# Carrying token number and share in the routed rows, direct scatter of results, and a rewritten quantised feed-forward in a vision-transformer kernel

**Profiler page.** One profiled execution on the slowest core, in us unless ns is written; L12 is line 12 of the kernel. 1 busy time (PEld: TensorE's weight loads), 2 busy tenths in 40 slices (PEclk: granted clock), 3 DMA queues, 4 the chain that ended last, 5 costly groups with the idle time before them and its releaser, 6 DMA issues. The chain is left out here.

```text
span 1081.5 us, 16674 instructions
## 1 busy us (share of the span) xinstructions
PE 865.6 (80%) x5986; PEld 607.6 (56%) x5987; DVE 445.0 (41%) x872; ACT 378.7 (35%) x832; POOL 206.9 (19%) x254
## 2 busy tenths in 40 slices
PE   7788888999883059999568668998998899865992
PEld 5456655777663037777337344765676566543771
DVE  3257746666526002222148664463004566520001
ACT  2446533443330013232112442544241455412330
POOL 3530003543300501111332011240000000011113
PEclk9879999888865569999758766999999899976995
DMA  9100000000009931111113004700000111101102
GB/s 328 35 2 1 2 1 2 1 1 1 1 3 235 293 79 48 47 47 47 44 40 99 1 1 98 166 2 22 4 1 1 55 47 47 47 12 42 36 23 70
DMA packets 37010, 54.91 MB, mean 51 GB/s; under 512 B 4396, under 2 KB 30156, under 8 KB 36848
## 3 DMA queue, kind: packets, MB, share of 16 engines
q1 hardware_dynamic: 25488, 39.63, 13.4%
q0 software_dynamic: 4608, 9.35, 2.9%
q10 hardware_dynamic: 6848, 5.02, 1.7%
HBM read 43.17 MB, written 10.82 MB: 50 GB/s over the span
## 5 line engine op out<-in xcount | busy, mean ns | idle before, releaser
L1680 PE MATMUL banks<-moe_wu,moe_xf 96*128 x256 | 92.2, 505 | 1.3 <-issue 0.8
L588 PE MATMUL banks<-x,a_wqkv 96*96 96x272 f32 x288 | 81.8, 429 | 5.3 <-PEq L79 5.3
L1680 PEld LDWEIGHTS banks<-moe_wu,moe_xf 96*128 96x128 f32 x256 | 47.6, 195 | 31.4 <-issue 4.9
L134 ACT ACTIVATE ln_sq<-x 96x544 f32<-96x544 f32 x32 | 21.0, 656 | 126.2 <-DVE x L126 126.1
L588 PEld LDWEIGHTS banks<-x,a_wqkv 96*96 96x96 f32 x288 | 49.9, 180 | 26.2 <-issue 13.5
L1939 DVE TENSOR_TENSOR moe_hid<-banks,moe_gs 128x384 f32<-128x384 f32 x32 | 17.9, 558 | 112.2 <-PE banks L1680 112.2
L876 ACT ACTIVATE a_vt<-banks 102x384 f32<-102x384 f32 x96 | 42.4, 488 | 47.5 <-PE banks L663 46.7
L663 PE MATMUL banks<-con,a_vx 96*102 96x96 f32 x384 | 45.5, 264 | 8.3 <-ACT a_vt L876 5.5
L142 PE MATMUL banks<-ln_sq,con 96*96 96x272 f32 x128 | 43.1, 467 | 11.0 <-ACT ln_rs L150 6.7
L1664 PE MATMUL banks<-con,moe_xs 128*96 128x128 f32 x64 | 12.7, 281 | 45.6 <-DMA moe_xs<-x_slots 45.1
L120 PE MATMUL banks<-h,con 96*96 96x272 f32 x128 | 41.7, 455 | 8.6 <-DVE x L126 3.9
(11 more groups left out here) (378 smaller groups left out, 1818.4 us busy)
## 6 DMA issues: line engine op xcount, KB each, us to landing
moe_wu<-in_moe_up SPq DMA_DIRECT2D x16, 576.0 KB, 15.7
f_w<-in_f_e SPq DMA_DIRECT2D x10, 576.0 KB, 14.8
moe_wd<-in_moe_down SPq DMA_DIRECT2D x16, 288.0 KB, 16.3
patch_px<-in_patches SPq DMA_DIRECT2D x4, 768.0 KB, 9.2
x_slots<-slots_zeros SPq DMA_DIRECT2D x1, 3072.0 KB, 19.9
moe_xs<-x_slots ACTq DMA_DIRECT2D x32, 96.0 KB, 1.9
y_slots<-moe_ys POOLq DMA_DIRECT2D x32, 96.0 KB, 1.9
f_wu<-in_f_up SPq DMA_DIRECT2D x4, 582.0 KB
```

Of the source, the lines that this page charges most:

```text
L134: nc.scalar.activation(env.sq[:, c % 2], chunk(self.x, c), ACT.Square).then_inc(self.squared, 1)
L588: last = nc.tensor.matmul(ps[2 + m][0:HD, 0:CW], wqkv[:, a, j * D + m * HD:j * D + (m + 1) * HD], chunk(x, c)[:, a], start=a == 0, stop=a ...
L1680: last = nc.tensor.matmul(ps[2 + 2 * p + u][:, 0:BW], xf[0:KU[a], p, a], wu[0:KU[a], bass.ds(e, 1), a, u * BW:(u + 1) * BW].rearrange("p e ...
```

**Old kernel.**

| | before |
|---|---|
| median of 3 runs | 1089.39 us (1085.34 to 1089.59) |
| profiled execution, its own time | 1083.69 us |
| its span | 1081.5 us, mean granted TensorE clock 0.86 |
| PE / PE weight load busy | 865.6 (80%) / 607.6 (56%) us |
| DVE / ACT / POOL busy | 445.0 (41%) / 378.7 (35%) / 206.9 (19%) us |
| DMA | 54.91 MB, mean 51 GB/s |
| L0 routed stage | 323 to 571 us of the span |
| L1 quantised stage | 610 to 664 us |
| L3 routed stage and output | 955 to 1081.5 us |

**Reference program.**

```python
# L0: 16 experts, top 2, FF = 384
probs = softmax(x2d @ w_router); vals, idx = top_k(probs, 2); vals = vals / sum(vals)
out = sum_e combine[:, e] * ((silu(gate_e) * up_e) @ w_down[e])      # gate_e, up_e = split(x2d @ w_gate_up[e])
# L1: 4-bit quantised, H = 768
xq = round(clip(x / mean(alpha_a1), -8, 7));  wq = round(clip(w / alpha_w, -8, 7))
h = gelu(xq @ wq1 * s1 + b1);  h = clip(h, -10, 10);  y = round(clip(h / mean(alpha_a2), -8, 7)) @ wq2 * s2 + b2
# L3: 4 experts, top 1, H = 768, with biases; each layer adds to the residual h
y = gelu(x @ W1[e] + b1[e]) @ W2[e] + b2[e],  e = argmax(x @ Wg + bg)
```

**Modification.** Routed stages: the token rows that are scattered carry more columns (token number and share in L0, 194 wide; token number and residual row in L3, 385 wide), in two `x_slots` tensors that are both zeroed at the start. When a tile has been loaded, VectorE takes its row numbers and its shares (or residual plus bias) from it, multiplies (or adds) them as the result leaves PSUM, and GpSimd scatters the result straight to its token's row, in L0 to `y_rows`, in L3 to the kernel's output. L0 then reads the rows back with ten plain DMAs on two queues, and TensorE turns and sums the two choices in PSUM; L3 has no part behind its last scatter, but turns the residual to token rows at its start. In L0 twelve of the 16 experts load at the start and four after the first two tiles came in, the shares come from the top-8 values, running sums are scans, and products on constants stand where TensorE would be idle. Quantised stage: three passes per half chunk instead of four per chunk, the two input passes that follow a scaling on ScalarE, bias added to the residual ahead of time on ScalarE, scale and addition in one VectorE operation from PSUM, and the down product and norm ordered anew. Cut to its core:

```diff
...
-    def load(self, sp):
-        for e in range(self.E):
+    def load(self, sp, some=None):
+        for e in some or range(self.E):
             sp.dma_start(self.wu[:, e], self.dram["up"][e]).then_inc(self.w_in[e], 16)
             sp.dma_start(self.wd[:, e], self.dram["down"][e].rearrange("(j p) f -> p j f", p=128)).then_inc(self.w_in[e], 16)
...
-            sp.dma_start(env.x_slots.rearrange("(t p) f -> p t f", p=128), zero[:, None, :].broadcast_to([128, MOE_TILES, D]))\
-                .then_inc(env.slots_zero, 16)
+            for slots, tiles, width in ((env.x_slots["moe"], MOE_TILES, D + 2), (env.x_slots["f3"], TOP1_TILES, 2 * D + 1)):
+                sp.dma_start(slots.rearrange("(t p) f -> p t f", p=128), zero[:, None, 0:width].broadcast_to([128, tiles, width]))\
+                    .then_inc(env.slots_zero, 16)
             for weights in ahead:
                 weights.load(sp)
-            sp.wait_ge(env.slots_zero, 16)
+            sp.wait_ge(env.slots_zero, 32)
...
         slot = sb("slot", [RT, K, NR], U32)
-        share = sb("share", [RT, 2, NR])
-        xtok = sb("xtok", [RT, NR, D])
-        xs = sb("xs", [RT, 2, D])
+        WIDTH = D + 2 if top2 else 2 * D + 1
+        xtok = sb("xtok", [RT, K, NR, WIDTH])
+        xs = sb("xs", [RT, 2, WIDTH])
+        back = sb("back", [RT, TL], U32)
...
+        yb = [xtok[:, k, :, 0:D] for k in range(K)]
...
+        x_slots, y_rows, AT = env.x_slots[name], env.y_rows if top2 else out, TL * RT
...
+        def read_back(eng, k):
+            for b in range(-(-NR // 2)):
+                t, n = 2 * b, min(2, NR - 2 * b)
+                at = AT + k * T + t * RT
+                if rows(t) == RT:
+                    eng.dma_start(yb[k][:, t:t + n], y_rows[at:at + n * RT, :].rearrange("(t p) d -> p t d", p=RT)).then_inc(y_back[b], 16)
+                else:
+                    eng.dma_start(yb[k][0:LAST, t], y_rows[at:at + LAST, :]).then_inc(y_back[b], 16)
+
         @block.sync
         def _(sp):
+            FIRST = 12
             if load_experts:
-                experts.load(sp)
-
-            for e in range(E):
+                experts.load(sp, range(FIRST))
+            for e in range(min(E, FIRST)):
                 sp.wait_ge(w_in[e], 32)
                 sp.sem_inc(w_ready, 1)
+            if load_experts:
+                for p in range(2):
+                    sp.wait_ge(x_in[p], 16)
+                experts.load(sp, range(FIRST, E))
+            for e in range(FIRST, E):
+                sp.wait_ge(w_in[e], 32)
+                sp.sem_inc(w_ready, 1)
+            for p in range(2):
+                sp.wait_ge(y_out[p], 16 * (TL // 2))
+            if norm_out:
+                read_back(sp, 0)
...
+            for t in range(0 if top2 else NR):
+                if t % 2 == 0:
+                    pe.wait_ge(xt_moved, t // 2 + 1)
+                for a in range(2):
+                    o = (t % 2) * D + a * HD
+                    last = nc.tensor.transpose(ps[1 + t // 2][0:rows(t), o:o + HD], env.h[:, a, t * RT:t * RT + rows(t)], env.ident[0:HD, 0:HD])
...
-            def norm_steps(t):
-                for part, c in sorted(norm_at.get(t, [])):
-                    (ln.mean, ln.var)[part](pe, c)
+            def turn_out(t):
+                pe.wait_ge(y_back[t // 2], 32)
+                if t >= 4:
+                    pe.wait_ge(added, t - 3)
+                n = rows(t)
+                for a in range(2):
+                    for k in range(K):
+                        last = nc.tensor.matmul(ps[2 + t % 4][0:HD, a * RT:a * RT + n], yb[k][0:n, t, a * HD:(a + 1) * HD], env.ident[0:n, 0:n],
+                                                start=k == 0, stop=k == K - 1)
+                last.then_inc(out_turned, 1)
...
-            for t in range(NR):
-                if top2:
-                    pe.wait_ge(weighed, t + 1)
-                else:
-                    pe.wait_ge(y_back[t], 16)
-                if t >= 4:
-                    pe.wait_ge(added, t - 3)
-                for a in range(2):
-                    last = nc.tensor.transpose(ps[2 + t % 4][0:HD, a * RT:a * RT + rows(t)], yb[0][0:rows(t), t, a * HD:(a + 1) * HD],
-                                               env.ident[0:rows(t), 0:rows(t)])
-                last.then_inc(out_turned, 1)
-                norm_steps(t)
-            norm_steps(NR)
-            norm_steps(NR + 1)
+            if norm_out:
+                env.idle_products(6, 3)
+                for t in range(5):
+                    turn_out(t)
+                ln.mean(pe, 0)
+                turn_out(5)
+                turn_out(6)
+                ln.mean(pe, 1)
+                ln.var(pe, 0)
+                turn_out(7)
+                turn_out(8)
+                ln.mean(pe, 2)
+                ln.var(pe, 1)
+                ln.mean(pe, 3)
+                ln.var(pe, 2)
+                env.idle_products(1, 3)
+                ln.var(pe, 3)
...
+                for k in range(K):
+                    nc.scalar.activation(xtok[0:n, k, 2 * b:2 * b + w, 0:D], ps[1 + b][0:n, 0:w * D].rearrange("p (t d) -> p t d", d=D), ACT.Copy)\
+                        .then_inc(xt_moved, 1)
...
             def load_x(i, p):
+                wait(act, row_taken, i * 2 - 2)
                 act.dma_start(xs[:, p], x_slots[bass.ds(i * RT, RT), :]).then_inc(x_in[p], 16)
...
                 act.preload_act_table_set("natural_log_exp_and_others")
+                for p in range(2):
+                    act.wait_ge(y_out[p], 16 * (TL // 2))
+                read_back(act, 1)
                 ln.overlapped(ln.square, ln.rstd, act, 0)
...
-            pool.wait_ge(env.slots_zero, 16)
+            pool.tensor_scalar(xtok[:, :, :, D], env.row_no[:, 0:K * NR].rearrange("p (k t) -> p k t", k=K), float(AT), None, ALU.add).then_inc(numbered, 1)
+            pool.wait_ge(env.slots_zero, 32)
             pool.wait_ge(slots_ready, 1)
-            pool.wait_ge(xt_moved, -(-NR // 2))
+            pool.wait_ge(xt_moved, 2 * -(-NR // 2))
+            pool.wait_ge(numbered, 1)
+            if top2:
+                pool.wait_ge(shared, 1)
             for t in range(NR):
                 for k in range(K):
                     nc.gpsimd.indirect_dma_start(x_slots, bass.IndirectOffsetOnAxis(ap=slot[0:rows(t), k, t:t + 1], axis=0),
-                                                 xtok[0:rows(t), t], None).then_inc(scattered, 16)
-
-            def body(i, p, ahead):
+                                                 xtok[0:rows(t), k, t], None).then_inc(scattered, 16)
+            for i in range(TL):
+                pool.wait_ge(row_taken, 2 * i + 2)
                 pool.wait_ge(y_moved, i + 1)
-                pool.dma_start(y_slots[bass.ds(i * RT, RT), :], ys[:, p]).then_inc(y_out[p], 16)
-
-            tiles_loop(pool, body)
-            for p in range(2):
-                pool.wait_ge(y_out[p], 16 * (TL // 2))
-            for t in range(NR):
-                for k in range(K):
-                    nc.gpsimd.indirect_dma_start(yb[k][0:rows(t), t], None, y_slots,
-                                                 bass.IndirectOffsetOnAxis(ap=slot[0:rows(t), k, t:t + 1], axis=0)).then_inc(y_back[t], 16)
+                nc.gpsimd.indirect_dma_start(y_rows, bass.IndirectOffsetOnAxis(ap=back[:, i:i + 1], axis=0), ys[:, i % 2], None)\
+                    .then_inc(y_out[i % 2], 16)
...
-                second = top8[:, :, 1:2].broadcast_to([RT, NR, E])
-                V.tensor_tensor(t0[:], pr[:], second, ALU.is_gt)
-                link(V.tensor_tensor(t1[:], pr[:], second, ALU.is_equal))
-                link(V.reduce_sum(r1[:], t0[:], AX_X))
-                link(V.tensor_scalar(r1[:], r1[:], -1.0, 2.0, ALU.mult, ALU.add))
-                a = running(t1, [t2, t3], E)
-                link(V.tensor_tensor(a[:], a[:], over(r1), ALU.is_le))
-                link(V.tensor_tensor(a[:], a[:], t1[:], ALU.mult))
-                link(V.tensor_tensor(a[:], a[:], t0[:], ALU.add))
+                for t in range(NR):
+                    last = V.max_index(at8[:, t], top8[:, t], pr[:, t])
+                link(last)
+                link(V.tensor_copy(at[:], at8[:, :, 0:K].rearrange("p t k -> p k t")))
+                for k in range(K):
+                    last = V.tensor_tensor(picked[:, k], over(at[:, k]), env.expert_no[:, None, :].broadcast_to([RT, NR, E]), ALU.is_equal)
+                link(last)
+                link(V.tensor_tensor(t2[:], picked[:, 0], picked[:, 1], ALU.add))
+                link(V.tensor_tensor(chosen[:], t2[:], valid, ALU.mult))
...
-            link(V.tensor_tensor(chosen[:], a[:], valid, ALU.mult))
-            for t in range(NR):
-                link(V.tensor_tensor(before[:, t + 1], before[:, t], chosen[:, t], ALU.add))
+                link(V.tensor_tensor_scan(flat(t2), env.same_expert, flat(t1), 0.0, ALU.mult, ALU.add))
+                link(V.tensor_scalar(t2[:], t2[:], 1.0, None, ALU.is_le))
```

(247 more changed lines are left out.)

120 lines of the change are left out of this document (43 added, 77 removed).

**Estimate beforehand.** The kernel was taken as a row of stages between barriers, so each shortened stage shortens the whole, with tile loops bound by TensorE. Terms -14 - 15 - 14 - 19 + 3 = -59 us gave 1031 us, 1014 to 1053 eight times in ten.

**Effect.** The edit saved 5.2% of the run time.

The changed kernel takes 1028.32 us (median of 4 runs, 1025.68 to 1030.11) against 1087.37 us for the kernel before in the same measurements: a ratio of 0.9482, with a 95% interval of 0.9448 to 0.9516, or 59 us less (53 to 60 by the interval). The profiled execution spans 1023.9 us, against 1081.5 before. Of the kernels in the experiments one, with the old quantised stage, had one execution of four in a slower state (1048.9 us), which its time and its ratio leave out.

A forecast was written before the change was run, and what follows sets the result against it.

The forecast's parts named there:

- The quantised stage: Quantised stage: a chunk costs 12.2 us and would cost some 7; 15 us less over the stage.
- L0's start: Start of the L0 routed stage: fewer experts queued ahead and fewer VectorE steps bring the first turn 14 us earlier.
- L0's end: L0, last result tile to last norm: scatter, plain loads, turns and norm need some 27 us, not 41; 14 less.
- L3's end: L3, last result tile to span's end: one last scatter of 4 to 5 us left of 24.3; 19 us less.
- L3's start: Start of L3: 18 more transposes for the residual and wider rows lengthen it by about 3 us.
- The tile loops: Tile loops of the routed stages: bound by TensorE, they stay as they are.
- The feared way to the other side: ScalarE's tile load waits for VectorE's row-number reads: 1.5 us in each of 44 tiles, +66 us, 1096 us; slower 0.03.
- Zeroing 2.4 MB more in the first stage: First stage: the extra zeroing hides behind other work, or costs a few us.

The follow-up runs named there:

- a third kernel: The changed kernel with all 16 experts of L0 loaded from the start of its stage, as before: 1042.1 us, ratio 0.9565 to the kernel before.

**Why the total came out as forecast, and which step did not.**

The main cause of the 59 us is that the two routed layers no longer wait for rows and weights to be moved ahead of and behind their tile loops: behind the last result tile stands one scatter instead of a phase of gathers (14.2 us less in L0, 18.9 in L3), and L0's first tile comes 15.7 us earlier. In the two traces L0's stage is 30.6 us shorter and L3's 18.4, together 49 of the 57.6 us between the spans. With L0's stage of before put back into the changed kernel it took 1056.4 us, 28 more than the changed kernel's 1028.3 (25 by the ratios to the kernel before); with L3's change alone the kernel before fell from 1084.2 to 1061.8 us, by 22, of which its trace shows 18 in L3. The quantised stage done alone gave 9.6.

That the forecast of 59 us less met the 59.1 of the medians so closely is luck in part: one of its five terms was 7 us too large, smaller misses the other way filled the gap, and the measured difference itself is known only to within some 4 us.

Point by point:

- **L0's start, forecast 14 us less, measured 15.7** (first turn 48.7 us after the stage's first weight load, 64.4 before). The forecast split it into 9 for the weights in the DMA queue and 5 for fewer VectorE steps. With all 16 experts loaded first again, the first turn came at 58.4 us: 9.7 are the queue's, 3.9 of them because the last scatters landed later and 5.8 because the load took longer; 6.0 are the rest. The scatter began 22.6 us after the stage's start instead of 26.7, so VectorE's shorter chain is 4.1 of that rest; what the other 1.9 are is open, and the old start itself took from 61.4 to 64.6 us in four traces. The first tile load took 1.9 to 2.1 us with the queue empty and 5.4 to 8.9 with weights in it. The Trainium skill, "DMA: Bandwidth & Descriptors", section on queues, rings and completion order, says that each DMA engine takes turns between its queues a packet at a time. The traces agree with that for the second part of the load only: in the kernel before, no packet of ScalarE's queue moved in the first 4.8 us after the issue, and then its packets ran mixed with the weights' until the load had landed (133 of its packets and 125 of the weights' between 384 and 385 us). In the other four traces with weights in the queue the first part was 2.3 to 5.3 us; in the changed kernel, with the queue empty, the first packets moved within 1.0 us of the issue. Why they waited is not shown.
- **L0's end, from the last result tile to the last norm, forecast 27 us in place of 41, measured 26.8.** Its parts came as forecast too: one scatter 3.5 us, the plain loads 4.1 where 5 were forecast. Eighteen gathers on GpSimd at 1.25 us each paced nine token tiles one by one. Now the first to the last turn take 11.1 us, TensorE busy in all of it at the full clock, where they took 23.4 with 13.9 busy. The products on constants are not the cause: without them the stretch to the next stage took 29.8 us instead of 28.5, and the clock rose by itself once the sums followed each other, so the higher clock came with the new order. With the old stage put back, TensorE had 0.7, 1.3, 3.1 and 4.3 us of work in four following stretches of 5 us while the gathers ran, and the clock stayed at half of 2.4 GHz to the last norm. That stretch took 45.9 us there, and 42.8 to 46.1 in the four traces with the old stage, so the gain is 14 to 17 us.
- **L3's end, forecast 19 us less, measured 18.9.** One scatter is left behind the last result tile: 5.4 us to the span's end, 24.3 before, and the same (5.25 us) with L3's change alone.
- **L3's start, forecast 3 us more, measured 2.0.** VectorE's chain to the chosen experts ends 1.4 us earlier, but the products that rank them now wait behind the 18 transposes of the residual: they start 9.8 us after the stage's start instead of 8.1. The first tile load, of rows twice as wide, took 2.6 us instead of 2.0.
- **The tile loops were called unchanged, and were**: 140.5 and 139.8 us, 74.0 and 72.6. The feared way to the other side, ScalarE's tile load waiting for VectorE to read the row numbers, cost nothing: VectorE's two small reads are 0.15 us each in L0, 0.16 and 0.36 in L3, and the loops' periods did not grow. Zeroing 2.4 MB more in the first stage, called hidden or a few us, did not show either: up to L0's first weight load it is 322.2 us, before 323.3.
- **The quantised stage, forecast 15 us less, measured 8.0 in the traces and 9.6 alone. This is the step that failed.** It said that a chunk costs 12.2 us and would cost 7, and took 12.2 from the distance of the last two of four chunks. But the distances of before were 5.8, 7.3 and 12.2 us, the new ones are 8.8, 8.4 and 6.6: from the first chunk's output to the last one's it is 25.3 and 23.8 us, almost nothing. The start, up to the first output, became 3.3 us longer (11.0 to 14.3). The scaling on ScalarE is not why, the quantised input is ready 1.7 us after the stage's start and was at 1.5; but the first Gelu starts at 4.3 instead of 2.2, as ScalarE now adds the bias and loads its table (until 3.5) and TensorE runs products on constants (until 3.6) first. Without these products the first Gelu starts at 3.5. The gain is behind the last output, 15.9 to 6.2 us, where before two norms and a part of a third were still to do, and now one and a part of another. The granted clock was 0.50 in that stretch and is 1.00; with the old stage in the changed kernel it was 0.92 and the stretch 11.5 us, so some 4 of these 9.7 us can be the clock's. So the term was mis-sized by reading one interval as the mean, and what the stage did gain came from its end, which the forecast did not count.
- What made up for those 7 us is small and spread: 1.7 us more at L0's start, 1.0 less lost at L3's, 0.2 more at L0's end, 0.1 less at L3's, 2.7 net in stretches that the forecast left alone; the last 1.5 is only that the medians lie 59.1 us apart and the two spans 57.6.

One thing stays partly open. Taking the quantised rewrite out of the finished kernel cost nothing that could be seen (1028.5 us against 1028.3), while putting it alone into the old one gave 9.6. In the traces the old stage took 47.0, 51.4 or 53.8 us with the same instructions, at mean granted clocks of 0.72, 0.64 and 0.57, and the new one 45.4 to 46.8. So the rewrite was worth 1 to 8 us, the less the better the clock that the old form met; why it met the better clock in the changed kernel is not shown, and one trace of each is too few to tell a rule from chance. No run takes L0's start and its end apart either, or the fewer VectorE steps from the rest: these shares are read from the traces.

**What to carry to other kernels.**

Look at what a loop's two ends wait for before touching a loop that its engine already fills: rows that carry their own destination and weight turn a gather phase behind the loop into one scatter per tile inside it, where GpSimd is idle. When a small load starts the critical path, hold back the weights that are needed late; the load's issue-to-use time shows only a part of the price of the full queue (5.8 of 9.7 us here), as the scatters ahead of it landed later too. Measure the period of a pipelined stage over all its chunks, and its fill and drain apart, before multiplying.

**What the runs showed of the hardware.**

The granted clock moves a stage by more than many edits do: identical instructions took 47.0 us in one kernel and 53.8 in another, at mean granted clocks of 0.72 and 0.57. In a third kernel 8.4 us went this way ahead of the first stage that differed (0.77 against 0.91 in one stretch of 40 us). A load issued behind weights on another engine's queue moved no packet for 4.8 us and then shared the DMA engines with them. An indirect DMA cost GpSimd 0.96 us plus 0.3 of issue whether its rows were 768, 776 or 1540 bytes wide, and one into the kernel's output let the span end 5.4 us after the result tile was begun. In L0's routing nine searches for the indices of the top values took a load of 0.08 us and a search of 0.17 each. A scan of 144 columns took 0.46 us, with two copies of 0.41 beside it to order the columns, where nine dependent additions of 0.17 stood.
